# Last stage of a decoder in two half chains, with its ternary weights made earlier

**Profiler page.** The page is one execution under the profiler, slowest core; times in us unless marked ns, Lnnn a source line. Parts: engine busy times, 40 slices in busy tenths (PEclk is TensorE's granted clock), DMA queues, the critical chain, the costliest instruction groups (busy, mean ns, idle before and its releaser), DMA issues. The chain is left out here.

```text
span 822.5 us, 19838 instructions
## 1 busy us (share of the span) xinstructions
PE 655.6 (80%) x8112; PEld 474.1 (58%) x8112; DVE 573.1 (70%) x1233; ACT 465.8 (57%) x725; POOL 361.1 (44%) x343
## 2 busy tenths in 40 slices
PE   6996789999999696864789789889798836997442
PEld 2332467877787574543377688667697813553232
DVE  4897678777777456557599766479769275785675
ACT  4573577777777424773588463569653423565232
POOL 6497377667665431346488400259700013552000
PEclk9799699999999977976799999989899966899585
DMA  7455500000000000000000000000000006000000
GB/s 241 156 205 142 160 2 4 2 3 2 2 4 2 2 1 1 1 1 1 0 2 3 1 2 2 1 2 2 2 1 2 2 2 204 2 1 2 0 1 25
DMA packets 19753, 24.50 MB, mean 30 GB/s; under 512 B 4472, under 2 KB 15936, under 8 KB 19664
## 3 DMA queue, kind: packets, MB, share of 16 engines
q1 hardware_dynamic: 19232, 23.23, 8.9%
q10 hardware_dynamic: 432, 0.01, 0.0%
HBM read 20.54 MB, written 2.69 MB: 28 GB/s over the span
## 5 line engine op out<-in xcount | busy, mean ns | idle before, releaser
L678 POOL TENSOR_TENSOR probs_lo<-probs,probs_hi 128x768 f16<-128x768 f32 x64 | 105.0, 1643 | 59.9 <-ACT probs L872 54.7
L929 DVE TENSOR_REDUCE max_cols<-banks 128x2 f16<-128x768 f32 x64 | 61.5, 961 | 19.7 <-PE banks L759 19.5
L871 ACT ACTIVATE probs_hi<-banks 128x768 f16<-128x768 f32 x64 | 51.8, 810 | 25.5 <-PE banks L781 25.1
L872 ACT ACTIVATE probs<-banks 128x768 f32<-128x768 f32 x64 | 51.5, 805 | 0.0
L2598 DVE TENSOR_REDUCE n_max_cols<-banks 128x2 f32<-128x512 f32 x64 | 41.0, 682 | 14.5 <-PE banks L2459 14.3
L2424 POOL TENSOR_TENSOR n_max_diag<-n_identity_h,n_max_cols 128x512 f16<-128x512 f16 x32 | 33.3, 1039 | 39.9 <-DVE n_max_cols L2598 33.1
L2557 ACT ACTIVATE n_probs<-banks 128x1024 f32<-128x1024 f32 x32 | 32.7, 1023 | 31.8 <-PE banks L2483 31.7
L1711 POOL TENSOR_TENSOR g_diag_products<-g_probs,identity_two 128x512 f32<-128x512 f32 x32 | 40.6, 1269 | 21.4 <-ACT g_probs L2025 13.4
L800 PE MATMUL banks<-values_hi,probs_hi 128*128 128x65 f16 x384 | 42.2, 195 | 6.7 <-DVE out_normal L946 3.7
L1704 POOL TENSOR_TENSOR g_values_lo<-g_values,g_values_hi 128x512 f16<-128x512 f32 x16 | 18.0, 1124 | 66.7 <-DVE g_values L2139 66.7
L1820 PE MATMUL banks<-g_values_hi,g_probs_cols_hi 128*128 128x65 f16 (+1 forms) x384 | 41.7, 198 | 2.8 <-DVE g_probs_cols_lo L2150 2.2
(11 more groups left out here) (526 smaller groups left out, 2305.0 us busy)
## 6 DMA issues: line engine op xcount, KB each, us to landing
c_wide<-ssm_c_rows SPq DMA_DIRECT2D x8, 512.0 KB, 4.6
abs_z<-ssm_c_rows SPq DMA_DIRECT2D x4, 512.0 KB, 3.9
soft_tail<-ssm_c_rows SPq DMA_DIRECT2D x4, 512.0 KB, 3.6
w_all<-in_L_ffn_w_dram SPq DMA_DIRECT2D x2, 512.0 KB
narrow_parts<-nk_parts SPq DMA_DIRECT2D x6, 128.0 KB, 2.9
narrow_parts<-nq_parts SPq DMA_DIRECT2D x6, 128.0 KB, 2.6
nk_terms<-narrow_parts SPq DMA_DIRECT2D x2, 384.0 KB, 3.5
nq_terms<-narrow_parts SPq DMA_DIRECT2D x2, 384.0 KB, 4.4
```

The source lines that it names most:

```text
L678: nc.gpsimd.tensor_tensor(flat(e_lo[n % 3][:]), flat(e[n % 2][:]), flat(e_hi[n % 3][:]), ALU.subtract)\
L871: nc.scalar.activation(e_hi[n % 3][:], banks_of(("unit", n))[:, :, 0:KEYS], ACT.Exp, scale=DK ** -0.5)
L872: nc.scalar.activation(e[n % 2][:], banks_of(("unit", n))[:, :, 0:KEYS], ACT.Exp, scale=DK ** -0.5)\
L929: nc.vector.tensor_reduce(max_col[n % 2][:].rearrange("p (h n) -> p h n", h=2)[:, :, 0], row_banks[:, :, 0:KEYS], AX.X, ALU.max, negate=Tr ...
```

**Starting point.**

| | us |
|---|---|
| median of 3 runs | 821.11 (818.6 to 821.6) |
| the profiled execution's own time | 824.35 |
| its span in the trace | 822.5 |
| VectorE busy | 573.1 (70%) |
| ScalarE busy | 465.8 (57%) |
| TensorE busy | 655.6 (80%), mean granted clock 0.891 |
| narrow attention, barrier to barrier | about 671 to 762 |
| last stage and store | about 762 to 822.5 |

**Task.**

```python
def act_quant(x):
    scale = 127.0 / jnp.clip(jnp.max(jnp.abs(x), axis=-1, keepdims=True), 1e-05)
    return jnp.clip(jnp.round(x * scale), -128, 127) / scale
def weight_quant(w):
    scale = 1.0 / jnp.clip(jnp.mean(jnp.abs(w)), 1e-05)
    return jnp.clip(jnp.round(w * scale), -1, 1) / scale
h = bit_linear(x, w1)                     # act_quant(x) @ weight_quant(w1), 128 -> 512
h = depthwise_conv1d(h, conv_w, conv_b)   # 3 taps along the tokens of one sequence
h = silu(h)
x = layernorm(x + bit_linear(h, w2))      # act_quant(h) @ weight_quant(w2), 512 -> 128
```

**Modification.** The weights of the last stage are loaded at the start of the narrow attention and made ternary there by VectorE, in f16 (w1) and bf16 (w2); the scale of w1 goes into the taps. The quantised columns become an f16 part and an f16 remainder, and the first product is the sum of two f16 products. The last stage works in two halves of two sequences: its filter has 8 items (half x chunk) with three buffers, the rounding of rows is shared by VectorE (two tiles) and ScalarE (two tiles), and each half has its own second product, norm and store, with the store in the same block.

```diff
 # narrow_attention
+            g.quantised.load(sp)              # first in SyncE's program
             for half in range(2):
 ...
-            g.quantised.load(sp)              # last in it
 # its TensorE program, behind the value projections
+            pe.wait_ge(magnitudes, 2)
+            nc.tensor.matmul(bank[0][:, 0:2], later.ones[:], later.mag[:], start=True, stop=True).then_inc(magnitude_psum, 1)
 # its VectorE program
             given.wait(dve)
+            later.wait(dve)
+            magnitude(0)                      # tensor_reduce of |w|
             for half in range(2):
+                if half:
+                    magnitude(1)
                 dve.wait_ge(k_hi_ready, half + 1)
 ...
+            dve.wait_ge(magnitude_psum, 1)
+            nc.vector.tensor_scalar(later.mean[:], bank[0][:, 0:2], 1.0 / (D * HID), LEAST, ALU.mult, ALU.max).then_inc(mean_taken, 1)
+            dve.wait_ge(mean_taken, 1)
+            steps.step(nc.vector.reciprocal(later.wscale[:], later.mean[:]))
+            steps.step(nc.vector.reciprocal(later.wback[:], later.wscale[:]))
+            for j, (wide, ternary) in enumerate(((later.w1, later.w1_ternary), (later.w2, later.w2_ternary))):
+                steps.step(nc.vector.tensor_scalar(wide[:], wide[:], later.wscale[:, j:j + 1], MAGIC, ALU.mult, ALU.add))
+                steps.step(nc.vector.tensor_scalar(wide[:], wide[:], MAGIC, 1.0, ALU.subtract, ALU.min))
+                steps.add(nc.vector.tensor_scalar(ternary[:], wide[:], -1.0, None, ALU.max))
+            steps.add(nc.vector.tensor_scalar(later.scaled_taps[:], later.taps[:], later.wback[:, 0:1], None, ALU.mult))
 # quantised_ffn, TensorE
-                for j in range(2):
-                    ins = nc.tensor.matmul(bank[2 * (c % 2) + j], w1[:, c * P:(c + 1) * P],
-                                           xqt[:, j * BANK:(j + 1) * BANK], start=True, stop=True)
+            def first_product(m):
+                hf, c = m // CHUNKS, m % CHUNKS
+                if c == 0:
+                    pe.wait_ge(lo_ready, hf + 1)
+                if m >= 2:
+                    pe.wait_ge(conv_ready, m - 1)
+                left = w1[:, c * P:(c + 1) * P]
+                nc.tensor.matmul(h_bank[m % 2], left, xqt_hi[:, hf, :], start=True, stop=False)
+                nc.tensor.matmul(h_bank[m % 2], left, xqt_lo[:, hf, :], start=False, stop=True).then_inc(h_psum, 1)
 ...
+            first_product(0)
+            first_product(1)
+            for m in range(2, ITEMS):
+                first_product(m)
+                if m - 2 < CHUNKS:
+                    turn_silu(m - 2)
+            pe.wait_ge(const_done, 3)
+            turn_hidden(0)
+            for m in range(CHUNKS, ITEMS):
+                turn_silu(m)
+            second_product(0)
+            turn_hidden(1)
+            second_product(1)
 # ScalarE
+            act.wait_ge(scales_ready, 1)
+            for t in range(N, TILES):
+                ins = nc.scalar.activation(xq[:, t, :], g.x[:, t, :], ACT.Identity, scale=scale[:, t:t + 1], bias=magic[:, 0:1])
+            for hf in range(2):
+                act.wait_ge(xt_psum, hf + 1)
+                nc.scalar.copy(xqt_hi[:, hf, :], xt_bank[hf]).then_inc(hi_ready, 1)
+            middle_tap(0)
+            middle_tap(1)
+            for m in range(2, ITEMS):
+                silu(m - 2)
+                middle_tap(m)
+            silu(ITEMS - 2)
+            silu(ITEMS - 1)
+            round_rows(0)                     # tiles 2 and 3 of the half
+            copy_turned(0)
+            round_rows(1)
+            copy_turned(1)
+            for hf in range(2):
+                root(hf)
+                finish(hf)
 # VectorE
+            for hf in range(2):
+                dve.wait_ge(hi_ready, hf + 1)
+                nc.vector.tensor_tensor(xqt_lo[:, hf, :], xt_bank[hf], xqt_hi[:, hf, :], ALU.subtract).then_inc(lo_ready, 1)
 ...
+            for m in range(ITEMS):
+                side_taps(m)
+            round_rows(0)                     # maxima and scales of the half, tiles 0 and 1
+            round_rows(1)
+            for hf in range(2):
+                rows(hf)                      # residual and norm statistics
+                finish(hf)
 # SyncE; store() and its block are gone
+            for hf in range(2):
+                sp.wait_ge(norm_dve, hf + 1)
+                sp.wait_ge(norm_act, 2 * (hf + 1))
+                sp.dma_start(rows[:, cols(hf), :], g.x[:, cols(hf), :]).then_inc(stored, 16)
```

More of the change, by code:

```diff
@@ L2320, in narrow_attention @@
         r = Resources(nc, ctx, g.sems, "narrow")
-        given = g.narrow
+        given, later = g.narrow, g.quantised
         w, bqk, bv, bo = given.w, given.bqk, given.bv, given.bo
@@ L2353, in narrow_attention @@
         y_psum, y_ready, dve_steps = (r.sem(n) for n in ("y_psum", "y_ready", "dve_steps"))
+        all_ones, magnitudes, magnitude_psum, mean_taken = (r.sem(n) for n in (
+            "all_ones", "magnitudes", "magnitude_psum", "mean_taken"))
         bank = [g.psum[:, i, :] for i in range(8)]
@@ L2405, in _ @@
                     spread(j, slice(1, GROUPS)).then_inc(terms_ready[half], 16)
-            g.quantised.load(sp)
         @block.gpsimd
         def _(pool):
+            nc.gpsimd.memset(later.ones[:], 1.0).then_inc(all_ones, 1)
             nc.gpsimd.memset(v_heads[:, :, :, NK], 1.0).then_inc(v_ones, 1)
@@ L2578, in _, with magnitude @@
             given.wait(dve)
+            later.wait(dve)
+            def magnitude(j):
+                nc.vector.tensor_reduce(later.mag[:, j:j + 1], (later.w1, later.w2)[j][:], AX.X, ALU.add,
+                                        apply_absolute_value=True).then_inc(magnitudes, 1)
+            magnitude(0)
             for half in range(2):
+                if half:
+                    magnitude(1)
                 dve.wait_ge(k_hi_ready, half + 1)
@@ L2661, in __init__ @@
         ]
+        half = lambda name, dt: ctx.enter_context(nc.sbuf_tensor(name, [P, HID], dt))
+        self.w1_ternary, self.w2_ternary = half("w1_ternary", F16), half("w2_ternary", BF16)
+        self.scaled_taps = self.sb("scaled_taps", [P, CHUNKS, 3])
+        self.ones = self.sb("all_ones", [P, P])
+        self.mag, self.mean, self.wscale, self.wback = (self.sb(f"weight_{n}", [P, 2]) for n in (
+            "magnitude", "mean", "scale", "back"))
 def quantised_ffn(nc, g, a):
@@ L2671, in quantised_ffn @@
         given = g.quantised
-        w1, w2, taps, cb = given.w1, given.w2, given.taps, given.cb
-        w2b = r.sb("w2_ternary", [P, HID], BF16)
-        ones = r.sb("all_ones", [P, P])
+        w1, w2, taps, cb, wback = given.w1_ternary, given.w2_ternary, given.scaled_taps, given.cb, given.wback
+        N = TILES // 2
         ident_b = r.sb("f_identity_b", [P, P], BF16)
[L2676 to L2682, removed]
-        xq = r.sb("x_quant", [P, TILES, D])
[L2684 to L2689, removed]
+        magic = r.sb("magic", [P, 2])
+        top, scale, back = (r.sb(n, [P, TILES]) for n in ("row_top", "row_scale", "row_back"))
+        xq = r.sb("x_quant", [P, TILES, D])
+        xqt_hi, xqt_lo = r.sb("x_quant_cols_hi", [P, 2, BANK], F16), r.sb("x_quant_cols_lo", [P, 2, BANK], F16)
+        conv = [r.sb(f"conv{i}", [P, BANK]) for i in range(3)]
+        act_cols = r.sb("silu_cols", [P, 2, CHUNKS, BANK])
+        top2, scale2, back2 = (r.sb(n, [P, TILES]) for n in ("row_top2", "row_scale2", "row_back2"))
         big = r.sb("rounded", [P, TILES, HID])
@@ L2701, in quantised_ffn @@
-        dve_steps, pool_steps = (r.sem(n) for n in (
-            "dve_steps", "pool_steps"))
+        const_done, scales_ready, rounded_act, xq_ready, xt_psum, hi_ready, lo_ready = (r.sem(n) for n in (
+            "const_done", "scales_ready", "rounded_act", "xq_ready", "xt_psum", "hi_ready", "lo_ready"))
+        h_psum, mid_ready, conv_ready, silu_ready, g_psum, scales2_ready, big_dve, big_act = (r.sem(n) for n in (
+            "h_psum", "mid_ready", "conv_ready", "silu_ready", "g_psum", "scales2_ready", "big_dve", "big_act"))
@@ L2703, in quantised_ffn @@
+        hq_dve, hq_act, hq_psum, hqt_ready, y_psum, norm_dve, norm_act, stored, dve_steps = (r.sem(n) for n in (
+            "hq_dve", "hq_act", "hq_psum", "hqt_ready", "y_psum", "norm_dve", "norm_act", "stored", "dve_steps"))
         bank = [g.psum[:, i, :] for i in range(8)]
-        pair = [g.psum[:, 2 * i:2 * i + 2, :] for i in range(4)]
+        xt_bank, h_bank, row_bank, turn_bank, y_bank = bank[0:2], bank[2:4], bank[4:8], bank[0:2], bank[2:4]
+        ITEMS = 2 * CHUNKS
+        cols = lambda hf: slice(N * hf, N * hf + N)
@@ L2705, in quantised_ffn, with _ @@
         block = ctx.enter_context(nc.Block())
+        @block.sync
+        def _(sp):
+            rows = g.out.rearrange("b (h p) c -> p (b h) c", p=P)
+            for hf in range(2):
+                sp.wait_ge(norm_dve, hf + 1)
+                sp.wait_ge(norm_act, 2 * (hf + 1))
```

(183 more changed lines are left out.)

62 lines of the change are left out of this document (14 added, 48 removed).

**Forecast.** The last stage, a chain after a barrier near 762 us with little overlap, was taken to show in the span. Terms: -7 - 3 - 1 + 1.2 = -9.8 us, of which 9 were kept: 812 us, range 807 to 817.

**Effect.**

| | before | changed |
|---|---|---|
| median, us | 821.6 | 811.99 |
| the profiled execution: time, span | 824.35, 822.5 | 808.25, 806.5 |

One of the 11 executions of the changed kernel took 1507.2 us, far out of line with the rest (808.1 to 816.3), and is not counted in the ratio. The two profiled executions differ by 16, more than the medians, so the traces have to be split by stage first. The view by stretches of before, then of the changed kernel, each for the narrow attention and for the last stage: the stretch, its length, the busy time of PE, PEld, DVE, ACT and POOL (and their instructions), TensorE's granted clock, the DMA share and GB/s.

What follows compares the result with a forecast made beforehand.

Steps and rivals of the forecast that it cites:

- The beginning of the stage: Last stage, row maxima to first filtered item: 13.4 us becomes 7.3, saving 6, plus 1.2 for the magnitudes: about 7.
- One reading in that sum: Last stage's beginning: two fp32 first products of 6.73 us for two chunks lie ahead of the first filtered item.
- The middle and the end: First filtered item to store: filter gains nothing (13 to 14 us after), sharing and overlap save 3, the store 1.
- The price in the narrow attention: VectorE waits for the loads and takes a magnitude before the first key parts: their saving and row scores 1.2 us late.
- The mis-sized term: Narrow attention's start: the last load, issued 1.5 to 2 us after 671.5, lands 3.6 us later, near 677.
- The strongest way to a slower time: Last stage: TensorE stays at its lower clock through interleaved products and transposes; with two other conditions 825 us, slower 0.05.

Runs made afterwards that it cites:

- the half chains alone: The changed kernel with the weights' loads, magnitudes and ternary work back where the kernel before has them and the first product in fp32: 817.37 us, ratio 0.9943.

**Why the prediction was right.**

The prediction was 812 us (807 to 817), and the kernel takes 811.99. The main cause is the last stage's chain, which became 11.0 us shorter in the first pair of traces (60.4 to 49.4); with a second trace of each form of the stage, 60.4 and 58.7 us stand against 49.4 and 51.2, in the mean 9.3 us less, beside 9.8 in the time. (The second trace of before is a run in which only the loads were issued earlier; its time was the same, ratio 1.0027.) The mechanism and the sum were right, but that the median came within 0.1 us of 812 is luck. The forecast was 7 us at the stage's beginning and 4 behind it, less a price of 1.2, together 9.8, of which 9 were kept; the traces give 7.0, 2.4 (mean of two) and no price, 9.4. Two terms were off and cancel, and two traces of one stage differ by 1.7 to 1.8 us.

- The beginning of the stage was to save 7 us. It saved 7.0: 14.6 to 7.6 us from the stage's first VectorE instruction to the first filtered item, and 7.6 again in a second trace. Undoing parts shows where they come from. With the weights made ternary in the last stage again the beginning takes 11.2 us, so 3.6 are the early weights. With the fp32 product as well it takes 11.7, so 2.9 against the kernel before are the half items and the rounding shared with ScalarE; those two were not run apart.
- One reading in that sum was wrong, without harm to it: the prediction put the 6.73 us of fp32 products for two chunks ahead of the first filtered item. The filter never waited for both: the item started 3.85 us after the first product did (776.64 less 772.79). With the fp32 product alone put back, that step took 2.11 us for half a chunk (763.68 to 765.79), with the f16 terms 1.08 (763.62 to 764.70); so the half item shortened the wait most. What the f16 terms save more, the remainder that VectorE has to make for them nearly takes back: the beginning takes 7.9 us with fp32 instead of 7.6.
- The middle and the end were to save 4 us: filter unchanged or 1 us longer, 3 us by sharing and overlap, 1 us at the store. In the first pair they saved 4.1 (45.9 to 41.8 us), in the second 0.7 (44.3 to 43.6), in the mean 2.4: this term was put too high. The filter took 14.1 us from its first item to the end of its last side tap, where it was 12.9. The 3.5 us that VectorE waited for the transposes ahead of the first row maxima are gone, because those transposes now run during the filter; but a new wait of 4.55 us stands ahead of the second half's maxima, in the second trace of 5.40. TensorE turns the first half's hidden rows (784.12, 1.87 us) before the second half's filtered ones (785.78, 2.78 us), and both halves' rows go to the same four banks, which VectorE's rounding of the first half holds until 783.24. Starting the second half's there would leave a wait of about 2 us, by estimate from these lines; no run tried it. With the early weights and the f16 product but a single chain the kernel took 816.2 us (ratio 0.9937, against 0.9881), so the two half chains are worth some 4 us in the time.
- The price in the narrow attention was put at 1.2 us and was nothing: from the first transposes to the first row scores it took 12.9 us before and 13.0 after. The mis-sized term is the landing of the loads. It was taken from where they were issued before, behind the narrow attention's other transfers (3.6 us); issued first, the last of them landed in 2.4, and the magnitude fell into the time in which VectorE waits for ScalarE's key parts.
- The strongest way to a slower time, TensorE at its lower clock through the interleaved stage, came in part: granted 0.60 over the last stage in one trace of the changed kernel, 0.67 in another. The stage took 1.8 us more in the first of these (51.2 against 49.4), not enough to undo the gain.

The narrow attention's shorter time in the first pair of traces (90.2 to 86.8 us) is no part of the effect. The changed kernel itself took 86.8 and 91.1 us there in two executions; with the early weight work but a single chain it took 90.9, and without the early work 86.7. At the same granted clock of 0.87 four traces agree: 86.7 and 86.8 us without the early work, 86.8 and 86.8 with it.

The early weights with the f16 product take 0.63% off when the rest is left as it was (interval 0.34 to 0.91%), and the half chains alone 0.57% (0.26 to 0.88%); together they take 1.19%. The early weights by themselves show in the traces (3.6 us of the beginning) but not clearly in the time: with them alone undone the ratio is 0.9904 (0.9869 to 0.9940), which overlaps the changed kernel's. What the f16 product is worth by itself stays open: with fp32 the last stage took 52.0 us, against 49.4 and 51.2, and the time was the same (ratio 0.9884, interval 0.9825 to 0.9942).

**What to carry to other kernels.**

In a last stage that is one chain, count from the first instruction to the first item of the steady loop: work that needs only constants can move into an earlier stage where its engine waits anyway, and a smaller first item starts the loop sooner. Before crediting a change with what two traces differ by, split the difference by stage: stages that the change does not touch show how much the clock alone moves. A transfer that is moved should not be priced by its old place: the same 2 KB load landed after 3.6 to 4.2 us in three traces where it was issued behind the narrow attention's other transfers, and after 2.3 to 2.5 in five where it was issued at that stage's start.

**What was not expected of the hardware.**

The clock's timing differs between executions of one program by as much as a part of this change is worth. In the changed kernel the narrow attention took 86.8 us at a granted clock of 0.87 and 91.1 at 0.82. In its last stage the product's instructions went from 0.63 to 0.38 us at 13.6 us after the stage's start in one trace and at 16.0 in another. The Trainium skill, "TensorE: Matmul & The Clock Gate", section "What's actually happening", says that the number of matmuls at the lower level differs from run to run of the same kernel, and puts the penalty at under 1% of a typical kernel's span. The traces show the first; as to the second, the two stages differ by 4.3 us and 1.8 us, together 0.75% of 810 us, and the whole spans of these two executions by 8.9 (806.5 and 815.4), 1.1%. That is nearly as much as the gain measured here.

A product that takes less time can come with a longer stay at the lower level. In the half items with fp32 products TensorE had its full clock 4.5 us after the first product, having been busy for 3.78 of them, and 4.6 (3.75 busy) where the weights were made ternary in the last stage as well; with the two f16 terms it took 7.1 us in two traces (5.32 busy) and 9.5 in a third (7.73 busy). This is no rule: in whole chunks, with eight f16 instructions in a row, the full clock came 1.2 us after the first product and was lost again for the later chunks (granted 0.50 from 776 to 785 us); and in the last stage of the kernel before, the first eight fp32 instructions took 6.73 us in one execution and 5.35 in another. What decides it stays open. The fp32 product of 512 columns took about 1.7 us at the lower level (eight instructions in 6.73 us, two to a product) and an f16 one 0.41 from start to start. The Trainium skill, "FP8 and Floating Point Precision", section "TensorE Precision Notes", gives fp32 four passes through the array; the two durations agree with that.
